# Second layer's expert tiles: a ring of its own for the results, sixteen deep, and copied row numbers

### Which function is being tuned?

```python
logits = jnp.einsum('bsd,de->bse', x, Wr) * SCALE
_, idx = jax.lax.top_k(logits + rb, K)            # K = 2
w = jax.nn.softmax(jnp.take_along_axis(logits, idx, axis=-1), axis=-1)
w_full = jnp.sum(jax.nn.one_hot(idx, E, dtype=x.dtype) * w[..., None], axis=-2)
h = jnp.einsum('bsd,edh->bseh', x, W1) * jax.nn.silu(jnp.einsum('bsd,edh->bseh', x, W3))
expert_out = jnp.einsum('bseh,ehd->bsed', h, W2)
out = jnp.einsum('bsed,bse->bsd', expert_out, w_full)
hs = jnp.einsum('bsd,dh->bsh', x, Ws1) * jax.nn.silu(jnp.einsum('bsd,dh->bsh', x, Ws3))
out = out + jnp.einsum('bsh,hd->bsd', hs, Ws2)
...
x = x + s * silu(out)                             # s: the second attention
```

### Which lines change?

The results get a ring of sixteen buffers: eight where they were, eight in the space of prob_more, which the second attention uses before. VectorE copies a tile's row numbers into m.ids, and the send reads them there. The load of rows waits for VectorE's result of the tile eight before, and no longer for its send; VectorE waits for the send of the tile sixteen before. At the ninth tile VectorE also waits for the end of the attention.

```diff
+YRING = 16
...
-        m.y_out = [e_ws[:, 2 * P * r:2 * P * (r + 1)].rearrange("p (t d) -> p t d", t=2) for r in range(AHEAD[1])]
+        m.y_out = [of[:, 2 * P * r:2 * P * (r + 1)].rearrange("p (t d) -> p t d", t=2)
+                   for of in (e_ws, over_prob) for r in range(YRING // 2)]
+        m.ids = [e_ids[:, r, :] for r in range(YRING)]
...
-    sent = [sem(f"h1_sent{r}") for r in range(ahead)]
+    sent = [again() for r in range(YRING)]
...
     def load_x(sp, i):
         r = i % ahead
-        wait_if(sp, sent[r], landed(ORDER1, ahead, i))
+        wait_if(sp, s["y_ok"], i - ahead + 1)
...
-        for r in range(ahead):
-            sp.wait_ge(sent[r], landed_all(ORDER1[:MIXED + HALVES], ahead, r))
+        for r in range(YRING):
+            sp.wait_ge(sent[r], landed_all(ORDER1[:MIXED + HALVES], YRING, r))
...
         def send_out(i):
-            r = i % ahead
+            r = i % YRING
             pool.wait_ge(s["y_ok"], i + 1)
             for k in range(pieces(ORDER1, i)):
                 pool.indirect_dma_start(D["tok1"], bass.IndirectOffsetOnAxis(
-                    ap=x_in[r][:, k, P:P + 1].bitcast(I32), axis=0), y_out[r][:, k, :], None
+                    ap=m.ids[r][:, k:k + 1], axis=0), y_out[r][:, k, :], None
                     ).then_inc(sent[r] if i < MIXED + HALVES else s["last_sent"], 16)
...
     def read_y(dve, i):
-        r, u = i % ahead, i % 2
+        r, x, u = i % YRING, i % ahead, i % 2
+        n = pieces(ORDER1, i)
+        wait_if(dve, sent[r], landed(ORDER1, YRING, i))
+        if i == YRING // 2:
+            dve.wait_ge(s["summed"], B)
+        dve.tensor_copy(m.ids[r][:, 0:n].unsqueeze(2), x_in[x][:, 0:n, P:P + 1].bitcast(I32))
         dve.wait_ge(s["down_ok"], i + 1)
-        wait_if(dve, sent[r], landed(ORDER1, ahead, i))
-        for k in range(pieces(ORDER1, i)):
-            out = dve.tensor_scalar(y_out[r][:, k, :], py[u][:, k * P:(k + 1) * P], x_in[r][:, k, P + 1:P + 2], None,
+        for k in range(n):
+            out = dve.tensor_scalar(y_out[r][:, k, :], py[u][:, k * P:(k + 1) * P], x_in[x][:, k, P + 1:P + 2], None,
                                     ALU.mult)
         out.then_inc(s["y_ok"], 1)
```

### What did one profiled run look like?

The page is one execution under the profiler, slowest core; times in us unless marked ns, Lnnn a source line. Parts: engine busy times, 40 slices in busy tenths (PEclk is TensorE's granted clock), DMA queues, the critical chain, the costliest instruction groups (busy, mean ns, idle before and its releaser), DMA issues.

```text
span 647.3 us, 15124 instructions
## 1 busy us (share of the span) xinstructions
PE 583.9 (90%) x4724; PEld 475.6 (73%) x4724; DVE 447.7 (69%) x1857; ACT 380.6 (59%) x925; POOL 420.0 (65%) x481
## 2 busy tenths in 40 slices
PE   7987899999999999999998909898799798999996
PEld 4755677777777777769897806777799687899982
DVE  6289977777777888735888648588999242444477
ACT  6634778788887888775343429345688432333332
POOL 8445567787887878863777558005777777766650
PEclk7967999999999999999999959999999899999999
DMA  8624645545544445734787630000116347888576
GB/s 254 174 74 138 206 136 159 155 147 168 166 151 152 149 149 158 223 107 136 235 247 236 210 117 26 0 2 33 55 52 239 123 148 222 250 269 255 184 233 192
DMA packets 67998, 102.44 MB, mean 158 GB/s; under 512 B 9328, under 2 KB 45808, under 8 KB 67920
## 3 DMA queue, kind: packets, MB, share of 16 engines
q1 hardware_dynamic: 58016, 76.68, 40.2%
q0 software_dynamic: 7168, 16.40, 7.0%
q10 hardware_dynamic: 2736, 8.41, 3.3%
HBM read 68.27 MB, written 33.18 MB: 157 GB/s over the span
## 4 chain that ended last, share of the span: by engine, by line
PE 45%; DVE 18%; POOL 17%; DMA 9%; issue 8%; ACT 2%; SPq 1%; DVEq 0%; POOLq 0%; ACTq 0%
POOL slots L1662 10%; DMA a_stacks<-parts 5%; PE a_p_s L1746 4%; PE a_p_s L787 4%; PE a_p_o L815 3%; PE a_p_t L800 3%; POOL tok L1476 2%; PE a_p_t L802 2%; PE a_p_t L801 2%; PE a_p_o L819 2%; PE a_p_s L878 2%; POOL tok L1669 2%; PE a_p_t L893 2%; PE a_p_misc L1758 1%; PE a_p_s L788 1%
## 5 line engine op out<-in xcount | busy, mean ns | idle before, releaser
L1662 POOL DMA_INDIRECT slots<-k_xn,k_pos x64 | 67.2, 1050 | 58.0 <-DVE k_pos L473 38.9
L1137 DVE CUSTOM_DVE_ANT_0 a_high<-a_p_s,f_shared 128x256 f32<-128x256 f32 x168 | 70.6, 420 | 33.0 <-PE a_p_s L788 32.6
L1433 POOL TENSOR_TENSOR a_high<-a_high,a_top 128x768 f32<-128x768 f32 x42 | 61.8, 1472 | 35.8 <-DVE a_top L1137 35.5
L787 PE MATMUL a_p_s<-a_stacks 72*128 72x256 bf16 x256 | 72.2, 284 | 10.1 <-DVE a_top L1137 6.8
L1045 ACT ACTIVATE a_prob_more<-a_p_t 128x384 f32<-128x384 f32 x128 | 63.1, 495 | 30.5 <-PE a_p_t L802 28.9
L1669 POOL DMA_INDIRECT tok<-a_e_ws,a_stacks x64 | 62.2, 972 | 24.8 <-issue 15.6
L1981 DVE TENSOR_TENSOR a_e_ws<-a_p_s,a_e_ws 128x512 f32<-128x512 f32 (+1 forms) x39 | 25.1, 643 | 61.8 <-ACT a_e_ws L1891 61.8
L1476 POOL DMA_INDIRECT tok<-a_fill,a_e_ids x39 | 39.0, 999 | 31.1 <-DVE a_fill L1364 20.2
L788 PE MATMUL a_p_s<-a_stacks 72*128 72x128 bf16 x256 | 57.0, 223 | 0.0
L1746 PE MATMUL a_p_s<-a_fill,a_stacks 128*128 128x256 f32 (+1 forms) x236 | 54.7, 369 | 0.0
L1433 POOL TENSOR_TENSOR f_cos_sin<-f_cos_sin,a_top 128x768 f32<-128x768 f32 x22 | 32.3, 1470 | 31.8 <-DVE a_top L1137 31.5
(11 more groups left out here) (360 smaller groups left out, 1804.1 us busy)
## 6 DMA issues: line engine op xcount, KB each, us to landing
a_stacks<-parts SPq DMA_DIRECT2D x64, 288.0 KB
a_stacks<-in_W SPq DMA_DIRECT2D x39, 384.0 KB, 4.1
a_e_ws<-in_W SPq DMA_DIRECT2D x23, 514.0 KB
slots<-a_fill ACTq DMA_DIRECT2D x19, 432.0 KB, 2.5
parts<-a_part SPq DMA_DIRECT2D x32, 192.0 KB, 2.5
a_stacks<-slots SPq DMA_DIRECT2D x29, 144.0 KB, 3.5
a_fill<-slots SPq DMA_DIRECT2D x19, 144.0 KB, 3.2
k_x<-in_x SPq DMA_DIRECT2D x8, 256.0 KB, 4.2
```

The source lines that it names most:

```text
L787: pe.matmul(p_s[n % banks][:, 0:S], q[:, P:S], k, start=True, stop=True)
L1137: dve.tensor_tensor_reduce(out=out[:, x, :], in0=p_s[n % banks][:, cols], in1=bias_q[:, h, at], scale=-1.0, scalar=3.0e38, op0=ALU.add, op ...
L1433: pool.tensor_tensor(arg[:, 0:subtracted, :], arg[:, 0:subtracted, :], top[r][:, t, 0:subtracted].unsqueeze(2).to_broadcast([P, subtracted ...
L1662: pool.indirect_dma_start(D["slots1"], bass.IndirectOffsetOnAxis(ap=R.pos[n][:, t:t + 1], axis=0), R.xn[:, t, :], None).then_inc(done, 16)
```

### How fast was the old version?

| | before |
|---|---|
| median of 3 runs | 645.0 us (644.41 to 647.64) |
| the profiled execution: time, span | 649.12 us, 647.3 us |
| TensorE (PE) busy | 583.9 us, 90% |
| VectorE (DVE) busy | 447.7 us, 69% |
| ScalarE (ACT) busy | 380.6 us, 59% |
| GpSimd (POOL) busy | 420.0 us, 65% |
| DMA, mean | 158 GB/s |

### What happened to the run time?

New time over old: 0.985, so faster.

The kernel after takes 638.08 us (median of 4 runs, 634.66 to 638.93), the kernel before beside it 645.69 us: 7.6 us less. The ratio is 0.985 with an interval of 0.981 to 0.989. Measured again beside the experiments, the same kernel had the ratio 0.989, 0.985 to 0.993 (third experiment). Ratios are worked out from fast runs alone (two of the eleven later runs were slow) and are not the quotients of the medians printed beside them, which are 0.988 and 0.991. So the kernel is faster, by some 1 to 1.5%.

A forecast was written before the change was run, and what follows sets the result against it. TensorE, nearly saturated in the second layer's expert tiles, was held to stop only for row loads waiting on GpSimd's sends. 645.0 - 5.4 (four gaps) + 0.2 (two copies) = 639.8 us, range 638.0 to 643.2.

The forecast's parts named there:

- What bounds the stage: Second layer's expert tiles: TensorE nearly saturated, stopping only for input rows; ninth tile's load waits for GpSimd's send at 529.9 us.
- The size of the waits: TensorE's idle times at the ninth and later tiles, 3.09, 0.94, 1.00 and 0.39 us, 5.42 in all, should go.
- Sixteen result buffers: Result ring in the expert tiles: sixteen are enough, GpSimd being about eight tiles behind at worst and faster than TensorE.
- The sends just keep up: End of expert tiles: last send at 619.9 us by computation; GpSimd without idle waits could start it at 619 us.
- The way to a slower kernel: Expert tiles: loads coincide with sends into the slots, landings stretch from 4 to over 8 us; 649 us; slower chance 0.04.
- The copies: Row-number copies fall into VectorE's idle time; two more before the final additions take back about 0.2 us.

The follow-up runs named there:

- third experiment: The kernel after the change, unchanged, timed again beside the kernel before, with a second trace: 641.72 us, ratio 0.989 (0.985 to 0.993).

### Why was the prediction right in its mechanism and too small in its size?

**The main cause.** The kernel became faster because the load of a tile's rows no longer waits until the result of the tile eight before has been sent. With that single wait put back into the new kernel, and its sixteen result buffers and copied row numbers kept, it took 647.06 us beside 647.62 of the kernel before (ratio 0.998, 0.995 to 1.001); the new kernel, measured with it, took 641.72 us (0.989, 0.985 to 0.993). In the traces, the work from the ninth tile on took 82.55 us in all three traces with free loads (the new kernel twice, and once with eight result buffers) and 88.60, 89.03 and 90.04 us in the three with tied loads (the wait put back, and the kernel before twice): 6.1 to 7.5 us.

**What bounds the stage: right.** The prediction had TensorE nearly saturated in the expert tiles and stopped only by row loads, the first for GpSimd's first send of results at 529.9 us. All waits for rows after the first tile's went, and no new one came in their place. The load of the ninth tile went out 7.8 us before it was needed; the prediction said some 8.

**The size of the waits: the step that failed.** The gain was summed as the idle times of four rows, 3.09, 0.94, 1.00 and 0.39 us, 5.42 in all, and with 0.2 us taken off for two copies the forecast was 5.2 us less, 639.8 us. The stretch that holds these waits, the expert tiles from the ninth on, became 6.48 us shorter from the trace before to the trace after. The prediction took the idle time of TensorE's rows for the whole cost of a wait, and it is less than that, for two reasons. A row's idle time counts from the modelled end of the group before. Without a wait the next group starts inside that end: the transposes start 0.89 us after a multiplication group that lasts 1.05. With the wait they started 4.15 us after it, so the first wait cost 4.15 - 0.89 = 3.26 us where its row says 3.09. Counted so, the four waits are 3.26, 1.10, 1.15 and 0.56 us, 6.07 in all. And a fifth wait, at the tenth tile, was short enough to hide wholly inside that end: the transposes started 1.02 us after the group before instead of 0.89, 0.13 us late. The rest of the 6.48, 0.28 us, is nearly all in the transposes after the five waits, each 0.05 us or so slower than without one. The weight loads of these transposes would have told more than TensorE's rows: their idle times are 3.28, 0.15, 1.13, 1.19 and 0.58 us, 6.33 in all. Besides, one trace does not give the size of the waits for every execution: in a second trace of the kernel before, the first wait was 3.99 us, TensorE's clock fell after it, and the stretch was 90.04 us, 7.49 more than without the waits.

**The range.** It went from 638.0 to 643.2 us. The median of 638.08 lies at its edge, and the ratio (0.9847 before rounding) applied to the 645.0 us of before gives 635.1, below it. The ratio of the second measurement, 0.9893, gives 638.1. With 6.1 to 7.5 us for the waits, which is what they cost in three traces, the sum would have come to between 637.7 and 639.1 us. By the first ratio the forecast of 639.8 us missed by 4.7 us, and 0.7 to 2.1 of them are the waits; the rest did not return in the second measurement, where the miss is 1.7 us, and stays unexplained.

**Sixteen result buffers: enough, and more than needed.** The prediction held sixteen for enough, since GpSimd is eight tiles behind at worst and faster than TensorE. Eight do as well: with eight the kernel took 639.97 us (0.987, 0.983 to 0.992), VectorE waited for no send, and the stretch was the same 82.55 us. There the first tile's two sends left at 526.4 and 527.6 us and, with 5.8 us to land at most, were done before VectorE came to the ninth result at 535.8 us. GpSimd, with 2.55 us for two sends against 2.84 us of TensorE for a full tile, gains distance from then on.

**The sends just keep up: right, and close to a limit.** The prediction let the last send of results start at 619.9 us if it goes by computation, and at 619 us if GpSimd has no pause. The trace after has no pause: its last send started 616.07 - 526.70 = 89.4 us after its first, where 70 x 1.27 us are 88.9. In a second trace of the new kernel TensorE was 2.7 us earlier at the last tile, and VectorE then idled 1.99 us for the first results read back. From the shared expert to the end it took 26.57 us instead of 25.67, so a part of what was won was lost there. With eight result buffers TensorE was 1.7 us earlier than in the first trace of the new kernel; VectorE then idled 0.28 us and nothing was lost (25.63 us). That the pace of the sends caps a further gain is read from these three traces; no run changed that pace.

**The way to a slower kernel: did not come.** The prediction feared that weight and row loads, going out earlier, would collide with GpSimd's sends of rows into the slots sorted by expert and take over 8 us to land instead of 4. In the trace after weights took 4.4 us in the median and 5.2 at most (4.1 and 5.1 before), rows 4.1 and 4.5 (3.6 and 4.9 before), and TensorE waited for no load between the first tile's and the end of the tiles.

**The copies: no cost seen.** The copies of row numbers take about 0.16 us each, in VectorE's idle time. The prediction allowed 0.2 us for them at the end; the stretch behind the last tile's multiplication grew by 0.03 us.

**What stays open.** The two traces first compared differ by 10.6 us, and 3.79 us of that lie ahead of the expert tiles. GpSimd's first send into the slots started at 440.3 to 442.2 us in the three traces with tied loads and at 438.7 to 439.2 in the other three. Two traces of the kernel before differ by 1.9 us there, so executions do vary. The change also acts only later: the wait whose return undid the gain is first met at the ninth tile's load, more than 70 us behind that point. This speaks for chance, but six traces do not show it.

### What carries over to other kernels?

A buffer should be given back by its last reader. When a send reads only a few numbers of a loaded tile, copying these aside lets the load go ahead of a slow queue; here that was worth 6.1 to 7.5 us and needed no additional result buffers. To price a wait of TensorE, take the distance between the starts of two groups with the wait and subtract that of the same groups where nothing is waited for (4.15 - 0.89 us here), rather than adding the idle times of the rows, and look at the weight loads' rows for waits that TensorE's own rows hide. Take more than one trace: of the eight waits of 2.86 to 3.99 us in these traces, five were followed by a lower clock, which costs more time.

### What did the runs show of the hardware?

The granted clock fell after a wait in some executions and not in others. Waiting for the first tile's rows, TensorE was idle for 3.62, 2.86, 3.12 and 3.05 us in four traces and the clock was at 1.2 GHz for a while after it (0.64 to 0.68 of full speed over 5 us); in two traces, after 1.46 and 3.06 us, it stayed at 2.4 GHz. At the ninth tile it stayed up after 3.09 and 3.30 us and fell after 3.99. The price can be read from the first transposes to the start of the second tile's upward multiplications: 3.55 and 3.56 us where the clock stayed, 4.87, 4.99, 5.23 and 6.49 where it fell, thus 1.3 to 2.9 us. The Trainium skill's page "TensorE: Matmul & The Clock Gate", section "Part 1: The HAM clock gate", says that the throttled state is the default and that activity releases it. In these tiles the traces agree in so far as the lower clock came after idle time and ended while TensorE was busy; but three waits, of 3.06, 3.09 and 3.30 us, brought no fall at all.

A wait for loaded rows shows first at the weight load of the transposes that read them: 3.28 us there beside 3.09 in TensorE's row, and 0.15 where TensorE's row has none.

GpSimd issued an indirect send of 128 rows every 1.27 us as a rule, 0.97 busy and 0.30 between. From issue to landing a send of 64 KB (128 rows of 128 numbers of 4 bytes) took 2.2 us at least, 4.0 in the median and 5.9 at most in the second trace of the kernel after. The Trainium skill's page "DMA: Bandwidth & Descriptors", section "Anatomy of one DMA — SWDGE (gpsimd) path", has a fixed part of about 2.0 us plus the bytes at 436 GB/s; an estimate by it is 2.15 us. The shortest landing agrees with it, the median does not, and in such a ring it is the landing that gives the buffer back.
